# The sine-decay product of the tokenizer's loop on GpSimd instead of VectorE

### Which function is being tuned?

```python
dt = jnp.exp(log_dt)
dtA = A * dt[:, None]
Ct = B[None] * C / (1.0 - dtA / 2) * dt[:, None]
dA = (1.0 + dtA / 2) / (1.0 - dtA / 2)
dA_log = jnp.log(dA)
l = jnp.arange(L, dtype=jnp.float32)            # L = 512
V = jnp.exp(dA_log[:, :, None] * l)
K = 2.0 * jnp.einsum('chn,hnl->chl', Ct, V).real
...
h = _L0_tok_ref(x, ...)                         # K, (16, 256, 512)
h = h + _L0_attn_ref(_layernorm(h), ...)
h = h + _L0_ffn_ref(_layernorm(h), ...)
```

### What was edited?

GpSimd forms R in a loop of its own, behind the few instructions that it had in the tokenizer, with the same waits: both halves of the chunk two back (which frees the buffer), and the sine. VectorE's loop keeps the two instructions that form L; the wait for all decays, which stood ahead of its first R, stands ahead of its second chunk, since L's second buffer holds operands of the decays until then.

```diff
@@ gpsimd, behind the memsets of lead @@
+            pool.wait_ge(s_pb, 1)
+            pool.wait_ge(s_er, NCH)
+            for ch in range(NCH):
+                t0, u = ch * CH, ch % 2
+                if ch >= 2:
+                    pool.wait_ge(half_ready, 2 * ch - 2)
+                pool.wait_ge(sin_ready, ch + 1)
+                pool.tensor_tensor(R[:, u], sn[:, u], ER[:, t0:t0 + CH], ALU.mult).then_inc(r_ready, 1)
+
@@ vector @@
             for ch in range(NCH):
                 t0, u = ch * CH, ch % 2
+                if ch == 1:
+                    dve.wait_ge(s_er, NCH)
                 if ch >= 2:
                     dve.wait_ge(half_ready, 2 * ch - 2)
                 for k in range(2):
                     dve.tensor_tensor(L[:, u, k]..., X[:, k, t0:t0 + CH]..., Pb[:, k, t0:t0 + CH]...,
                                       ALU.mult).then_inc(l_ready, 1)
-                dve.wait_ge(sin_ready, ch + 1)
-                if ch == 0:
-                    dve.wait_ge(s_er, NCH)
-                dve.tensor_tensor(R[:, u], sn[:, u], ER[:, t0:t0 + CH], ALU.mult).then_inc(r_ready, 1)
```

### What did one profiled run look like?

One profiled execution on the slowest core, in us unless ns is written; L12 is line 12 of the kernel. 1 busy time (PEld: TensorE's weight loads), 2 busy tenths in 40 slices (PEclk: granted clock), 3 DMA queues, 4 the chain that ended last, 5 costly groups with the idle time before them and its releaser, 6 DMA issues. The chain is left out here.

```text
span 1590.7 us, 32698 instructions
## 1 busy us (share of the span) xinstructions
PE 1451.4 (91%) x12350; PEld 938.1 (59%) x12350; DVE 1210.0 (76%) x2359; ACT 952.5 (60%) x2340; POOL 587.9 (37%) x612
## 2 busy tenths in 40 slices
PE   3699499999999999999878888699999799999997
PEld 2388267776766677777656666566665344444443
DVE  8898467777777777777715265369998899999996
ACT  7798378787888888787723143378885233233331
POOL 1000145544455555444500000037777533333332
PEclk9699689999999999999987899899999999999999
DMA  3033522333333332333262064457874344444443
GB/s 97 6 91 97 174 82 98 98 106 111 115 111 99 98 98 98 98 106 105 86 219 82 14 213 146 142 172 219 218 209 127 93 96 103 101 98 107 99 100 86
DMA packets 238093, 183.75 MB, mean 116 GB/s; under 512 B 168560, under 2 KB 169968, under 8 KB 237936
## 3 DMA queue, kind: packets, MB, share of 16 engines
q1 hardware_dynamic: 237936, 181.66, 39.8%
HBM read 94.37 MB, written 59.97 MB: 97 GB/s over the span
## 5 line engine op out<-in xcount | busy, mean ns | idle before, releaser
L1218 PE MATMUL al_ps<-w,al_xT 128*128 128x512 f32 (+2 forms) x1024 | 352.6, 498 | 0.0
L1218 PEld LDWEIGHTS al_ps<-w,al_xT 128*128 128x128 f32 x1024 | 193.1, 194 | 127.5 <-issue 107.3
L2376 POOL TENSOR_TENSOR ff_zq<-ff_z,ff_back 128x1024 bf16<-128x1024 fp8e4 x64 | 122.5, 1915 | 210.9 <-DVE ff_z L2400 210.9
L2342 ACT ACTIVATE ff_sg<-af_ps 128x1024 f32<-128x1024 f32 x64 | 65.5, 1024 | 148.8 <-PE af_ps L2425 148.8
L911 POOL TENSOR_TENSOR al_qv<-al_qv,al_qe 128x512 f32<-128x512 f32 x48 | 63.1, 1314 | 220.7 <-PE al_ps L1281 220.7
L2425 PE MATMUL af_ps<-wuT,xqT 128*128 128x512 bf16 x512 | 122.4, 382 | 6.8 <-DVE ff_z L2392 4.9
L2446 PE MATMUL af_ps<-wdT,ff_zT 128*128 128x512 bf16 x512 | 122.4, 382 | 5.6 <-DMA ff_zT<-ff_zq 5.6
L2425 PE MATMUL af_ps<-wgT,xqT 128*128 128x512 bf16 x512 | 121.9, 381 | 1.8 <-ACT ff_sg L2342 1.8
L2196 PE MATMUL af_ps<-ag_w,ag_aT 128*128 128x512 f32 x256 | 112.6, 593 | 1.7 <-ACT af_ps L2032 1.7
L896 POOL TENSOR_TENSOR al_qk<-al_r 128x512 f32<-128x512 f32 x64 | 82.4, 1288 | 69.3 <-DVE al_r L1093 69.0
L1045 ACT ACTIVATE al_p<-al_ps,al_mx 128x64 f32<-128x64 f32 x512 | 107.8, 355 | 0.0
(11 more groups left out here) (329 smaller groups left out, 3269.4 us busy)
## 6 DMA issues: line engine op xcount, KB each, us to landing
al_hx<-h_s SPq DMA_DIRECT2D x36, 256.0 KB, 2.7
o_s<-al_o SPq DMA_DIRECT2D x32, 272.0 KB, 2.2
h_s<-tk_w SPq DMA_DIRECT2D x16, 512.0 KB, 3.8
v_s<-al_v SPq DMA_DIRECT2D x32, 256.0 KB, 2.3
k_s<-al_kT SPq DMA_DIRECT2D x32, 256.0 KB, 2.4
q_s<-al_qT SPq DMA_DIRECT2D x32, 256.0 KB, 2.7
lt_k<-k_s SPq DMA_DIRECT2D x16, 512.0 KB, 4.9
lt_v<-v_s SPq DMA_DIRECT2D x16, 512.0 KB, 3.7
```

Of the source, the lines that this page charges most:

```text
L1218: ins = pe.matmul(out, xT[:, T, k], w[:, k, cols], start=False, stop=True, skip_group_check=True)
L2376: pool.tensor_tensor(zq[:, u].rearrange("p (k s) -> p k s", s=QB), z8[:, u].rearrange("p (k s) -> p k s", s=QB), back[:, u, :, None].to_br ...
```

### How fast was the old version?

| what | before |
|---|---|
| time, median of 3 runs | 1595.02 us (1592.81 to 1596.01) |
| profiled execution: time, span | 1592.48 us, 1590.7 us |
| TensorE matmuls, busy | 1451.4 us, 91% |
| VectorE busy | 1210.0 us, 76% |
| ScalarE busy | 952.5 us, 60% |
| GpSimd busy | 587.9 us, 37% |
| L506 (L = X Pb), 32 times on VectorE | 71.8 us, 2285 ns each |
| L513 (R = sn ER), 16 times on VectorE | 19.6 us, 1225 ns each |
| L317 (sine), 16 times on ScalarE | 16.4 us, 1026 ns each |

### What did the forecast say?

TensorE bounds the tokenizer loop at 5.74 us until R on GpSimd lengthens the loop to say 6.1: 5.4 us over 15 chunks plus 1.14 at the start, +6.5 us, giving 1601.5 us, between 1597 and 1607.

### What happened to the run time?

Change in run time: +0.90%.

| what | before | after |
|---|---|---|
| time, median | 1593.91 us (4 runs) | 1607.36 us (1605.40 to 1610.27, 4 runs) |
| ratio, 95% interval | | 1.0090 (1.0061 to 1.0118) |
| profiled execution: time, span | 1592.48 us, 1590.7 us | 1610.27 us, 1608.5 us |
| products of R and L: first start, last start | 66.5, 157.3 us | 69.7, 173.3 us |
| GpSimd busy | 587.9 us | 632.8 us |

The account below looks back on a forecast made before the run.

Parts of the forecast that it names:

- the ring: Tokenizer loop: products, whole turns off, sine, R, next products; about 4.9 us with R on VectorE, say 6.1 on GpSimd.
- the slack: Tokenizer loop before: R was ready at 107.33, 0.92 us before the next products started at 108.25.
- That TensorE and not VectorE set the period before: Tokenizer loop: TensorE runs without a wait and sets the 5.74 us period; taking 1.22 us off VectorE gains nothing.
- The rival that VectorE paced the loop: Tokenizer loop: period falls to ScalarE's 5.23 us, some 7.5 us less, 1587 us; faster by over 0.2% got 0.06.
- That the ring becomes 3.57 us up to the sine's end, 2.37 for R on GpSimd and 0.1 to 0.2 for handovers, about 6.1 us: Tokenizer loop: say 6.1 us over the 5.74 period, so TensorE waits some 0.36 us in each of 15 chunks, 5.4 us.
- the 2.37: R's length on GpSimd in the tokenizer, from a 128x1024 float32 row taking 2365 ns against VectorE's 1226.
- That 1.14 us are lost at the start: Ahead of the tokenizer loop's first products: the first R, started when the sine comes, ends 1.14 us later.
- The sum: Whole kernel: 5.4 us of TensorE waits in 15 chunks and 1.14 us at the start, +6.5 us.
- The branch "if VectorE's traffic slows it to 2.7 us, about 1607": Tokenizer loop: R on GpSimd takes 2.7 us because of VectorE's traffic, whole time about 1607 us; no chance of its own.

### Why the prediction had the way of the change, but half of the loss

**The main cause.** The kernel lost 13.5 us because R, the sine times its decay, takes longer on GpSimd beside VectorE's work, and so makes the loop's period 6.57 us instead of 5.74. In the tokenizer's loop TensorE's products of L and R, the whole turns it takes off the next phase, ScalarE's sine, R and the next products follow one another in a ring. With R on VectorE the ring was shorter than TensorE's own work of 5.74 us a chunk and cost nothing. With R on GpSimd it is 6.57 us long and sets the period. R takes longer there for two reasons. GpSimd alone needs 2.36 us for it instead of 1.23, and VectorE's L (the other operand, two products of twice R's size) and GpSimd's R hold each other up when they run at once, which makes R 2.75 us, and the first R 4.23 us. The two cost about the same: most of GpSimd's own 1.13 us fills the slack that the ring had, and 0.44 us a chunk is left of it (period 6.18 against 5.74), while the overlap adds its whole 0.39. With the overlap taken away (the second chunk's L behind the first R, later L's cut to a sixteenth) the kernel took 7.7 us more than before; the changed kernel on the same chip took 15.0 us more.

**That TensorE and not VectorE set the period before: held.** VectorE was busy 11.36 of 11.60 us in a stretch of two chunks. With its L cut to a sixteenth and R kept on it, it was busy 3.36, and the time stayed: ratio 1.0000 (0.9985 to 1.0015). The rival that VectorE paced the loop, at 1587 us, fell with it. What told them apart beforehand was the slack: R was ready 0.92 us before the products needed it.

**That the ring becomes 3.57 us up to the sine's end, 2.37 for R on GpSimd and 0.1 to 0.2 for handovers, about 6.1 us: the step that failed is the 2.37.** The rest came out nearly as forecast: 2.55 + 1.03 us up to the sine's end, handovers of 0.13 and 0.10. With L cut to a sixteenth the period was 6.18. But beside the full L the product takes 2.75 us, the period is 6.57, and TensorE loses 0.83 a chunk instead of 0.36. The price came from a GpSimd product of the same size elsewhere in the kernel, 2351 to 2374 ns, and VectorE's L beside R was put at nothing in the likeliest case. In the kernel before, that row has this neighbour (start and duration in us, engine, line, operation):

```profile
1034.73 2.35 POOL L1939 TENSOR_TENSOR ag_a<-ag_a,ag_o 128x1024 f32<-128x1024 f32 x1 [125.38 <-DVE ag_a L2105]
1035.68 1.22 DVE L2088 TENSOR_REDUCE ag_sm<-ag_p 128x64 f32<-128x1024 f32 x1 [1.02 <-ACT ag_p L1999]
```

VectorE runs a reduction there, with one input, and neither engine is slowed. In the tokenizer it multiplies two float32 tiles in SBUF, as GpSimd does, and the two engines nearly take turns. The Trainium skill, "SBUF — State Buffer", section "SBUF: two separate sides", says that VectorE and GpSimd share a pair of SBUF ports, that a VectorE instruction with two SBUF inputs competes for it with a GpSimd instruction that reads SBUF, and that whichever starts first has it for the whole instruction while the other blocks. The traces agree on who loses: GpSimd first, VectorE lost 1.87 of 2.02 us of overlap; VectorE first, the first R lost 1.87 us. They differ in one thing: GpSimd, though first, still lost 0.39 us in nearly every chunk, and that 0.39 is what lengthens the ring from 6.18 to 6.57 us.

**That 1.14 us are lost at the start, the plain difference between the two engines' times for the first R: mis-sized.** The first products start 3.2 us later. The second chunk's L used to wait behind the first R on the same engine; on two engines they run together, and R, second to start, took 4.23 us. With that L made to wait for R it took 2.34 us, and the products started 1.83 us sooner.

**The sum.** +6.5 us was forecast for the likeliest case and 13.5 us measured. Of the forecast, 5.4 us lay in the 15 periods and 1.14 at the start; the trace shows 12.8 and 3.2. What the forecast describes is the kernel without the overlap, and that kernel cost 7.7 us. The branch "if VectorE's traffic slows it to 2.7 us, about 1607" named this cause and came close to the 1607.36 us measured, but it stood at the edge of the range instead of its middle, without a row for its 2.7. That it came so close is in part luck: it started from 1595.02 us where the time before came out at 1593.91, and it knew nothing of the longer start.

### What carries over to other kernels?

Before work moves to an engine that looks idle, find the ring that the work is a link of, and compare the ring's length with the period: an engine that is 98% busy need not be the pace, and a slower engine in the ring may become it. Take the price of the moved instruction from a row whose neighbours on the other engine are like those at the new place; a row beside VectorE reductions says nothing about one beside VectorE products of two tiles. An order that one engine's queue gave for free (R ahead of the next L) is lost when the work is split over two, and may have to be put back with a wait.

### What did the runs show of the hardware?

- Products of two float32 SBUF tiles on VectorE and GpSimd hold each other up, and mostly the later starter pays. VectorE's R took 3.37 us instead of 1.23 beside a GpSimd product that had begun 0.58 us earlier; such a product in every chunk, for which nobody waited, made the kernel slower by 2.0%.
- The earlier starter does not always lose. In the changed kernel most of the R's lost about 0.39 us to a full L that began 0.74 us into them. The second R, with an L that began 1.42 us into it, lost nothing (start and duration in us, engine, line, operation):

```profile
75.47 2.36 POOL L386 TENSOR_TENSOR tk_w<-tk_xin,tk_er 128x1024 f32<-128x1024 f32 x1 [5.93 <-ACT tk_xin L317]
...
76.89 5.29 DVE L517 TENSOR_TENSOR tk_l<-tk_x,tk_pb 128x2048 f32<-128x2048 f32 x2 [9.56 <-PE tk_ps L579]
```

  In the second trace of the changed kernel that L began 0.81 us into the second R, which took 2.35 us. With L cut to a sixteenth, its two short instructions still began inside R and took 1.97 us together, against 0.49 with R on VectorE, but R stayed at 2.36. What decides whether the earlier one loses time was not tried.
- The stages behind the loop vary from run to run by as much as half of the effect. This is one stretch of the same work (from the first load of `lt_k` to the first `ag_a`) in the first trace of the changed kernel, and then in its second trace:

```profile
825.20:1052.00 226.80, 187.68 (x1444) 145.74 (x1443) 94.26 (x175) 68.61 (x244) 1.41 (x2) 0.84 0.36 122
```

```profile
825.70:1046.20 220.50, 180.82 (x1445) 139.54 (x1443) 94.25 (x176) 68.20 (x244) 1.41 (x2) 0.87 0.37 126
```

  It took 226.80 and 220.50 us, with a mean granted clock of 0.84 and 0.87, between TensorE's two levels of 1.2 and 2.4 GHz; TensorE was busy 187.68 and 180.82 us of it. With L cut and R on GpSimd the stretch took 226.5 us, in the kernel before 221.7. Since one kernel shows both, the difference is not put down to any edit; what decides it was not tried. For an effect of some microseconds in one stage, the starts inside that stage say more than a few whole times.
